# First-layer expert weights split during attention and kept in DRAM, an earlier batch tail, 39 tiles instead of 40

## The chip, the cores and the metric

The kernel runs on one core of a Trainium2 chip. The metric is the device time of one execution in microseconds (us). The kernel is written engine by engine: TensorE (PE), VectorE (DVE), ScalarE (ACT), GpSimd (POOL) and SyncE (SP) each have their own program, run in order, and meet only at semaphores. SP issues nearly all DMAs.

## What is computed

A gated cross-attention layer and a gated mixture of experts, over 8 batches of 512 tokens of width 256:

```python
x = x + tanh(g_xattn[0]) * xattn(layernorm(x), ctx, Wq, Wkv, Wout, bout)
x = x + tanh(g_ffn[0])   * ffn(layernorm(x), w_red, wg, w1, b1, w2, b2)

# xattn: 16 heads of 16; keys and values from concat(ctx, x); query i sees keys j <= i + 512
attn = softmax(where(mask, -inf, q @ k.T * 0.25)); out = (attn @ v) @ Wout + bout
# ffn: 8 experts; each token goes to the one with the highest gate
idx = argmax(softmax((x @ w_red) @ normalised(wg).T)); score = its gate
h = gelu(x @ w1[idx] + b1[idx]); y = h @ w2[idx] + b2[idx]; out = y * score
```

w1 is 8 x 256 x 1024 and w2 is 8 x 1024 x 256, both float32.

## The kernel before

**Stages.** `project` makes the parts of q, k and v and puts them into DRAM. `attend` does attention, and the routing of the tokens to experts. `experts` works through the sorted rows in tiles of 128 tokens. The stages follow one another; no engine starts on the next before all are through.

**Split weights.** Expert matmuls run on pairs of bfloat16: a float32 weight becomes its bfloat16 value (high) and the rest (low), and three matmuls stand for one product. w2 is split during attention: SP loads half an expert into one of two `stage` buffers, and GpSimd makes the pair (`split_w2`: a copy, L689, then a subtraction, L692) in quarters 1 and 3 of each batch. w1 is not split until attention is over, since its place `W1` in SBUF holds the q, k and v of attention (`Arena`) until then: SP loads w1 in four pieces (`load_w1`), ACT makes the high halves (`high_w1`, L406), and DVE and GpSimd the low ones (`low_w1`, L412), in between the last batch's tail. In `experts` a tile's own w1 pair (1 MB) is copied from `W1` to `wide` (`own_w1`, L1321), two tiles ahead; `TILES` = 40 tiles run whatever the counts are.

**A batch of attention** is 4 quarters q (4 heads each) of 16 sixteenths u. At (q, u) PE computes a head's scores with keys as rows (`key_scores`, into a ring of three PSUM banks `psS`), then for a later quarter the scores with queries as rows (`row_scores`, into a ring of two banks `psA`), then at odd u the product with the values (`values`). ACT takes exponentials of `psS` (L966), DVE takes the row maxima of `psA` (`maxima`, L721), and GpSimd clears the diagonals above the mask (`clear`, L680) after sixteenths 11 and 15. `ring.reused` gives the count to wait for before a bank is written again: with two banks, what goes in after `row_scores` u waits for the maxima of u - 1.

**A batch's tail** (output projection, layer norm, gating, ranks) runs woven into the next batch, at places written out by hand: `TAIL_ROW` and `TAIL_COL` for PE, `TAIL_DVE` for DVE, conditions on (q, u) for ACT. PE's steps 0 to 3 are `project_out`, 4 and 5 `hidden_rows`, 6 `reduced`, 7 `logits`, 8 `ranks`. Steps 0 to 3, 7 and 8 take a bank of the `psA` ring as an entry between the row scores. GpSimd does `divide`, `rstd` and `scatter` (an indirect DMA of the rows to their sorted places). The last batch's tail stands alone after attention. Then SP writes a block of padding rows behind each expert's rows (L646), and `experts` begins.

Of the kernel before, what the change touches and what calls it, by code (L numbers as in the profile page):

```python
# [5 lines left out]
F32 = mybir.dt.float32  # L6
BF16 = mybir.dt.bfloat16
# [6 lines left out]
P = 128  # L14
# [29 lines left out]
TILES = 40  # L44
# [347 lines left out]
def w1_views(c, w):  # L392

    n = 2 * KC * 2 * FF
    v = c["W1"][:, w * n:(w + 1) * n].rearrange("p (k a n) -> p k a n", a=2, n=FF)
    return v[:, :, 0, :], v[:, :, 1, :], c[f"wide{w % 2}"][:].rearrange("p (k n) -> p k n", n=FF)


def load_w1(sp, c, w1, w, w1_in):
    sp.dma_start(w1_views(c, w)[2], w1[2 * w:2 * w + 2].rearrange("e (k p) n -> p (e k) n", p=P)).then_inc(w1_in[w % 2], 16)  # L400


def high_w1(act, c, w, w1_in, w1_hi):
    hi, lo, t = w1_views(c, w)
    act.wait_ge(w1_in[w % 2], 16 * (w // 2) + 16)
    act.activation(hi, t, ACT.Copy).then_inc(w1_hi, 1)  # L406


def low_w1(eng, c, w, w1_hi):
    hi, lo, t = w1_views(c, w)  # L410
    eng.wait_ge(w1_hi, w + 1)
    return eng.tensor_tensor(lo, t, hi, ALU.subtract)  # L412


def attend(nc, c, ar, x, w1, b1, w2, parts_d, v_d, sums_d, inv_d, rows_d):
# [7 lines left out]
    with ExitStack() as s:  # L423
# [8 lines left out]
        stage = [sb(f"stage{p}", [P, FC * D // 2], F32) for p in range(2)]  # L432
# [50 lines left out]
        w2_in, w1_in = ([sem(f"{n}{p}") for p in range(2)] for n in ("w2_in", "w1_in"))  # L483
        w2_hi, w2_lo, w1_hi = sem("w2_hi"), sem("w2_lo"), sem("w1_hi")
        w1_lo = [sem(f"w1_lo{p}") for p in range(2)]
# [14 lines left out]
        passed_pool, passed_dve = sem("passed_pool2"), sem("passed_dve2")  # L500
# [23 lines left out]
        TAIL_ROW = {(1, 10): 0, (1, 12): 1, (1, 14): 2, (2, 0): 3, (3, 4): 7, (3, 12): 8}  # L524
        TAIL_COL = {(2, 12): 4, (2, 14): 5, (3, 1): 6}
# [37 lines left out]
        with nc.Block() as block:  # L563
            @block.sync
            def _(sp):
# [29 lines left out]

                sp.dma_start(b1n, b1.rearrange("e (c p) -> (e c) p", p=P)).then_inc(bias_in, 16)
# [4 lines left out]
                def body(b, first, last):  # L601
                    kind = (first, last)
                    for q in range(QUADS):
# [17 lines left out]
                        if q < 2:  # L621
                            wait(sp, w2_lo, 2 * b + q - 1)
                            sp.dma_start(stage[q][:].rearrange("p (k n) -> p k n", n=D),
                                         w2[bass.ds(b, 1), q * FF // 2:(q + 1) * FF // 2, :]
                                         .rearrange("a (k p) n -> p (a k) n", p=P)).then_inc(w2_in[q], 16)
# [8 lines left out]
                sp.wait_ge(row_out, 16 * NB * (B - 1))  # L634
# [16 lines left out]
            def _(pool):  # L651
# [30 lines left out]

                def split_w2(b, k):

                    v = c["W2"][:, bass.ds(b * (FC * 2 * D) + k * FC * D, FC * D)].rearrange("p (k a n) -> p k a n", a=2, n=D)
                    t = stage[k][:].rearrange("p (k n) -> p k n", n=D)
                    pool.wait_ge(w2_in[k], 16 * (b + 1))
                    pool.sem_inc(passed_pool, 1)
                    pool.tensor_copy(v[:, :, 0, :], t).then_inc(w2_hi, 1)  # L689
                    pool.wait_ge(w2_hi, 2 * b + k + 1)  # L690
                    pool.sem_inc(passed_pool, 1)
                    pool.tensor_tensor(v[:, :, 1, :], t, v[:, :, 0, :], ALU.subtract).then_inc(w2_lo, 1)  # L692
# [24 lines left out]
            def _(dve):  # L717
# [28 lines left out]
                def tail(tb, b, kind, name):  # L746
# [18 lines left out]
                    def stats(n):  # L765
                        ins = dve.bn_stats(st[:, n, :], row[:, n, 0:D])
# [75 lines left out]
                    return [lambda: x1(0), lambda: x1(1), lambda: x1(2), lambda: x1(3), token, lambda: stats(0), lambda: stats(1), lambda: stats(2),  # L842
                            lambda: stats(3), mean, scalars, logits, differ, candidates, least, one_hot, total, inverse,
# [3 lines left out]
                TAIL_DVE = ((1, 10), (1, 12), (1, 14), (2, 0), (2, 1), (2, 1), (2, 2), (2, 3), (2, 4), (2, 5), (2, 7), (3, 4),  # L847
                            (3, 5), (3, 6), (3, 7), (3, 8), (3, 9), (3, 10), (3, 11), (3, 12), (3, 13), (3, 14))
# [413 lines left out]
def experts(nc, c, b2, rows_d, out):  # L1262

    out_d = out.rearrange("b t d -> (b t) d")
    U = 4
# [270 lines left out]
```

## Time and profile before

| | |
|---|---|
| median of 3 runs | 1273.19 us (1273.0 to 1273.69) |
| profiled execution, its own time | 1272.85 us |
| its span, first to last instruction | 1271.1 us |
| PE / DVE / ACT / POOL busy, share of the span | 89% / 65% / 56% / 27% |
| mean granted clock of PE | 0.948 |
| attention with its steady tail, one batch | 91.5 us |
| last attention result read out | 949.0 us |
| first load of a tile's rows | 1027.9 us |

An execution's time contains what lies around the span (1.75 us here). In the rows, a form such as `128x1 f32<-128x896 f32` is partitions by elements of output and input; what stands in brackets is the idle time before an instruction and what ended it. Ends of PE's matmuls are modelled.

### The profile page before, as it was taken

To read this page: it belongs to the slowest core of one execution; us is meant where nothing else is said; L and a number is where in the kernel's file an instruction comes from. 1 tells how busy PE (TensorE), PEld (TensorE's weight loads), DVE (VectorE), ACT (ScalarE), POOL (GpSimd) and SP (SyncE) were. 2 spreads that over 40 slices of the span, in tenths; PEclk is the share of its full clock that TensorE was granted. 3 is DMA by queue.
4 is the path that set the end of the run, shared out by engine and by line. 5 is a ranking of instruction groups with operands and counts; after the bars stand their busy time and mean duration, and the time that the engine had idled before them with its cause. 6 is when DMAs were issued, how large, how long until landed. Compare 5 with 4: busy or idle time off the path is not lost. (4 is left out here: it accounts for less than half of the span.)

```text
span 1271.1 us, 28538 instructions
## 1 busy us (share of the span) xinstructions
PE 1126.5 (89%) x8626; PEld 621.8 (49%) x8627; DVE 831.1 (65%) x1405; ACT 712.0 (56%) x1585; POOL 344.6 (27%) x361
## 2 busy tenths in 40 slices
PE   4998897999999999999999999999971339999997
PEld 2656552333443443443444443443320239999996
DVE  5743327777777777778778778777601636666675
ACT  2554450767676676676676676667651424444443
POOL 5643340112322322322323223223231311111111
PEclk9999995999999999999999999999995569999999
DMA  4599951757666565664754845845114456656662
GB/s 137 220 313 267 370 223 65 113 94 117 124 96 123 112 97 123 119 104 107 125 101 102 142 78 110 135 77 112 28 39 156 145 206 223 245 218 232 239 231 102
DMA packets 96228, 189.67 MB, mean 149 GB/s; under 512 B 18029, under 2 KB 58799, under 8 KB 89904
## 3 DMA queue, kind: packets, MB, share of 16 engines
q1 hardware_dynamic: 92720, 180.56, 55.6%
q0 software_dynamic: 3456, 8.46, 2.5%
q8 instruction: 27, 0.44, 0.2%
q14 instruction: 25, 0.20, 0.1%
HBM read 95.95 MB, written 46.88 MB: 112 GB/s over the span
## 5 line engine op out<-in xcount | busy, mean ns | idle before, releaser
L721 DVE TENSOR_REDUCE nm<-psA 128x1 f32<-128x640 f32 (+3 forms) x512 | 514.2, 1020 | 151.2 <-PE psA L1009 144.2
L966 ACT ACTIVATE wide<-psS 128x512 f32<-128x512 f32 (+1 forms) x896 | 445.9, 574 | 189.4 <-PE psS L1025 187.5
L1025 PE MATMUL psS<-W 104*128 104x512 bf16 (+3 forms) x1024 | 288.5, 346 | 15.5 <-ACT wide L966 13.9
L1037 PE MATMUL psO<-wide,W 128*32 128x512 f32 (+3 forms) x2048 | 226.7, 526 | 1.7 <-POOL wide L680 1.6
L1007 PE MATMUL psA<-W 96*128 96x512 bf16 x512 | 201.7, 394 | 15.1 <-PEq L193 7.5
L680 POOL TENSOR_SCALAR_AFFINE_SELECT wide<-wide 128x512 f32<-128x512 f32 x128 | 78.4, 636 | 454.4 <-ACT wide L966 454.4
L1025 PEld LDWEIGHTS psS<-W 104*128 104x128 bf16 x1024 | 79.6, 98 | 229.4 <-ACT wide L966 188.1
L1359 ACT ACTIVATE g<-fH,b1T 128x128 f32<-128x128 f32 x320 | 91.6, 369 | 117.0 <-PE fH L1448 111.8
L1008 PE MATMUL psA<-W 96*128 96x128 bf16 (+3 forms) x512 | 156.9, 307 | 0.0
L1448 PE MATMUL fH<-hh,wide 128*128 128x128 bf16 x1920 | 121.8, 221 | 5.7 <-DVE hh L1385 5.7
L1448 PEld LDWEIGHTS fH<-hh,wide 128*128 128x128 bf16 x1920 | 115.1, 99 | 7.9 <-issue 6.2
L1009 PE MATMUL psA<-mask_q,identb 128*128 128x128 bf16 x512 | 115.0, 225 | 0.0
L1459 PE MATMUL fY<-W,gh 128*128 x640 | 111.4, 273 | 0.2
L1339 POOL DMA_INDIRECT out_dram<-res,ids x40 | 39.8, 995 | 203.7 <-DVE res L1409 202.1
L242 POOL TENSOR_TENSOR part<-rest,part 128x512 bf16<-128x512 f32 x48 | 63.9, 1337 | 94.3 <-ACT part L317 93.8
L1459 PE MATMUL fY<-W,gl 128*128 x320 | 87.2, 273 | 0.0
L278 DVE SCALAR_TENSOR_TENSOR rest<-psQ,part 128x512 f32<-128x512 f32 x48 | 31.9, 681 | 80.0 <-ACT part L310 74.2
L1009 PEld LDWEIGHTS psA<-mask_q,identb 128*128 128x128 bf16 x512 | 50.5, 99 | 66.2 <-issue 7.7
L1007 PEld LDWEIGHTS psA<-W 96*128 96x128 bf16 x512 | 50.0, 98 | 51.3 <-DVE nm L721 20.3
L1037 PEld LDWEIGHTS psO<-wide,W 128*32 128x32 f32 x2048 | 43.8, 108 | 53.6 <-issue 44.3
L1047 PE MATMUL psA<-wout,ot 128*128 128x256 f32 x128 | 37.8, 425 | 34.7 <-POOL ot L665 25.8
L1459 PEld LDWEIGHTS fY<-W,gh 128*128 128x128 bf16 x640 | 62.4, 98 | 9.8 <-issue 1.1
(158 smaller groups left out, 1178.8 us busy)
## 6 DMA issues: line engine op xcount, KB each, us to landing
wide<-W SPq DMA_DIRECT2D x40, 1024.0 KB
W<-qk_parts SPq DMA_DIRECT2D x192, 128.0 KB, 5.1
qk_parts<-part SPq DMA_DIRECT2D x16, 1152.0 KB, 6.8
v_quads<-vs SPq DMA_DIRECT2D x8, 2048.0 KB, 9.6
W<-v_quads SPq DMA_DIRECT2D x32, 512.0 KB, 7.1
W<-qk_parts SPq DMA_DIRECT2D x192, 64.0 KB, 4.5
stage<-in_L_ffn_w_dram SPq DMA_DIRECT2D x16, 512.0 KB, 3.8
wide<-in_L_ffn_w_dram SPq DMA_DIRECT2D x4, 2048.0 KB, 7.9
```

The source lines that it names most:

```text
L242: pool.tensor_tensor(part[p][hf][:, 2, k * 512:(k + 1) * 512], rest[u % 2][:], part[p][hf][:, 1, k * 512:(k + 1) * 512], ALU.subtract).the ...
L680: pool.affine_select(out=diagonal, in_=diagonal, compare_op=ALU.is_ge, fill=0.0, base=0, pattern=[[0, HQ], [1, P]], channel_multiplier=-1) ...
L721: dve.tensor_reduce(nm[q % 2][:, i, h:h + 1], ps[:, 0:TM + (i + 1) * P], AX.X, ALU.max, negate=True).then_inc(row_read, 1)
L966: act.activation(pr[g % 2][:, h, 512 * k:512 * k + width(bank)], psS[cols_r.bank(kind, "exp", q, u, k)][:, 0:width(bank)], ACT.Exp).then_i ...
L1007: pe.matmul(ps[:, 0:TM], mine, ks[q][0:SROWS, h, 0:TM], start=True, stop=True)
L1008: pe.matmul(ps[:, TM:nk], mine, ks[q][0:SROWS, h, TM:nk], start=True, stop=False)
L1009: pe.matmul(ps[:, nk - P:nk], c["identb"][:], c["mask_q"][:], start=False, stop=True).then_inc(row_done, 1)
L1025: ins = pe.matmul(ps[:, at:at + nq], ks[q][0:SROWS + MROWS, h, kb * P:(kb + 1) * P], qs[q][0:SROWS + MROWS, h, q0:T], start=True, stop=True)
L1037: ins = pe.matmul(psO[32 * h:32 * h + 32, q0:T], vq[q][:, kb, h, :], pr[g % 2][:, h, at:at + T - q0], start=kb == 0, stop=kb == KB - 1)
L1359: ins = act.activation(g[r % 2][:, f, :], psH[2 * (r % 2) + j][:, k, :], ACT.Gelu, bias=b1T[:, bass.ds(e * FC + f, 1)])
L1448: ins = pe.matmul(psH[2 * p + j][:, k, :], own[p][:, kc, a, f * P:(f + 1) * P], hh[p][:, kc, b, :], start=n == 1, stop=n == 3 * KC)
L1459: ins = pe.matmul(psY[p][:, 0:D], (gl if b else gh)[p][:, f, :], W2[:, bass.ds(at + (f * 2 + a) * D, D)], start=f == 0 and m == 0, stop=f ...
```

## The change

GpSimd splits w1 too, during attention. SP loads a piece of weights in each quarter (`load_weights`: two of w1, then two of w2); GpSimd splits it in the quarter after; the finished pair of w1 goes to a DRAM tensor `w1s_d` (`store_w1`) out of a place in `W2` that the last expert's w2 fills only at the end. Tiles load their w1 pair from DRAM. The w1 work after attention is gone. The tail's places in the next batch are moved forward, DVE's statistics stand between the projections, and `scatter` comes before the quarter's `clear`. SP waits for the scattered rows at another place: before, for all but the last batch's, ahead of the last `repack`; now for every batch's, ahead of the padding writes. There are 39 tiles.

```diff
-TILES = 40
+TILES = 39
...
-        TAIL_ROW = {(1, 10): 0, (1, 12): 1, (1, 14): 2, (2, 0): 3, (3, 4): 7, (3, 12): 8}
-        TAIL_COL = {(2, 12): 4, (2, 14): 5, (3, 1): 6}
+        TAIL_ROW = {(1, 9): 0, (1, 11): 1, (1, 13): 2, (1, 15): 3, (2, 14): 7, (3, 3): 8}
+        TAIL_COL = {(2, 8): 4, (2, 10): 5, (2, 12): 6}
...
+                def load_weights(b, q):
+
+                    wait(sp, w_lo, 4 * b + q - 1)
+                    sp.sem_inc(passed_sp, 1)
+                    if q < 2:
+                        src = w1[bass.ds(b, 1), q * P:(q + 1) * P, :].rearrange("a p n -> p (a n)")
+                        sp.dma_start(stage[q][:], src).then_inc(stage_in[q], 16)
+                    else:
...
+                def store_w1(b, k):
+
+                    sp.wait_ge(w_lo, 4 * b + k + 1)
+                    sp.sem_inc(passed_sp, 1)
+                    sp.dma_start(w1s_d[bass.ds(b, 1), :, k].rearrange("a p s n -> p (a s) n"), w1p[k]).then_inc(w1_st[k], 16)
...
-                        if q < 2:
-                            wait(sp, w2_lo, 2 * b + q - 1)
...
+                        load_weights(b, q)
+                        if q in (1, 2):
+                            store_w1(b, q - 1)
...
                 sp.wait_ge(pv_done, 4 * B * QUADS)
-                sp.wait_ge(row_out, 16 * NB * (B - 1))
                 repack(B * QUADS - 1, QUADS - 1)
                 collect(B - 1)
                 spread(B - 1)
-                for w in range(4):
-                    if w >= 2:
-                        sp.wait_ge(w1_lo[w - 2], 1)
-                    load_w1(sp, c, w1, w, w1_in)
-
+                for k in range(KC):
+                    sp.wait_ge(w1_st[k], 16 * E)
+                sp.wait_ge(row_out, 16 * NB * B)
                 sp.wait_ge(pad_ready, 1)
...
+                def split(hi, lo, t, loaded, k, n):
+
+                    pool.wait_ge(stage_in[k], loaded)
+                    pool.sem_inc(passed_pool, 1)
+                    pool.tensor_copy(hi, t).then_inc(w_hi, 1)
+                    pool.wait_ge(w_hi, n)
+                    pool.sem_inc(passed_pool, 1)
+                    pool.tensor_tensor(lo, t, hi, ALU.subtract).then_inc(w_lo, 1)
...
                     for q in range(QUADS):
-                        if q in (1, 3):
-                            split_w2(b, q // 2)
+                        if q == 0 and not first:
+                            split_w2(b - 1, 1)
+                        elif q in (1, 2):
+                            split_w1(b, q - 1)
+                        elif q == 3:
+                            split_w2(b, 0)
                         if q == 2 and not first:
                             rstd(b - 1)
+                        if q == 3 and not first:
+                            scatter(b - 1)
                         clear(b, kind, q, 2)
                         clear(b, kind, q, 3)
                         if q == 0 and not first:
                             divide(b - 1)
                         if q == 3 and not first:
-                            scatter(b - 1)
                             pool.wait_ge(row_out, 16 * NB * b)
 
                 iterate(pool, body)
+                split_w2(B - 1, 1)
                 divide(B - 1)
-                low_w1(pool, c, 1, w1_hi).then_inc(w1_lo[1], 1)
...
-                    return [lambda: x1(0), lambda: x1(1), lambda: x1(2), lambda: x1(3), token, lambda: stats(0), lambda: stats(1), lambda: stats(2),
-                            lambda: stats(3), mean, scalars, logits, differ, candidates, least, one_hot, total, inverse,
+                    return [lambda: x1(0), lambda: stats(0), lambda: x1(1), lambda: stats(1), lambda: x1(2), lambda: stats(2),
+                            lambda: x1(3), token, lambda: stats(3), mean, scalars, logits, differ, candidates, least, one_hot, total, inverse,
                             score, ranks, slot_sum, slot_ints]
...
-                TAIL_DVE = ((1, 10), (1, 12), (1, 14), (2, 0), (2, 1), (2, 1), (2, 2), (2, 3), (2, 4), (2, 5), (2, 7), (3, 4),
-                            (3, 5), (3, 6), (3, 7), (3, 8), (3, 9), (3, 10), (3, 11), (3, 12), (3, 13), (3, 14))
+                TAIL_DVE = ((1, 9), (1, 10), (1, 11), (1, 12), (1, 13), (1, 14), (1, 15), (2, 0), (2, 0), (2, 1), (2, 4), (2, 14),
+                            (2, 15), (3, 0), (3, 0), (3, 1), (3, 2), (3, 2), (3, 2), (3, 3), (3, 4), (3, 5))
...
-                    if k == 0:
-                        low_w1(dve, c, 0, w1_hi).then_inc(w1_lo[0], 1)
-                    if k == 11:
-                        low_w1(dve, c, 2, w1_hi)
...
-                low_w1(dve, c, 3, w1_hi)
...
-                                    if (q, u) in ((2, 9), (2, 10)):
-                                        normal(b - 1, u - 9)
+                                    if (q, u) in ((2, 5), (2, 6)):
+                                        normal(b - 1, u - 5)
...
-                                    if (q, u) == (3, 7):
+                                    if (q, u) == (3, 0):
                                         gates(b - 1)
...
-                for w in range(3):
-                    high_w1(act, c, w, w1_in, w1_hi)
...
-        own = [c[f"wide{p}"][:, 0:WIDE // 2].bitcast(BF16).rearrange("p (k a n) -> p k a n", a=2, n=FF) for p in range(2)]
+        own = [c["W1"][:, p * WIDE:(p + 1) * WIDE].rearrange("p (k a n) -> p k a n", a=2, n=FF) for p in range(2)]
...
-                    at = sp.value_load(c["tile_w"][0:1, bass.ds(t, 1)], min_val=0, max_val=(E - 1) * WIDE)
                     wait(sp, h_done, 2 * (t - 1))
-                    sp.dma_start(own[r % 2].rearrange("p k a n -> p (k a n)"), W1[:, bass.ds(at, WIDE)]).then_inc(own_in[r % 2], 16)
+                    sp.sem_inc(passed_sp, 1)
+                    e = expert_of(sp, t)
+                    sp.dma_start(own[r % 2].rearrange("p k a n -> p (k a n)"),
+                                 w1s_d[bass.ds(e, 1)].rearrange("a p k s n -> p (a k s n)")).then_inc(own_in[r % 2], 16)
```

`split_w1(b, k)` calls `split` on `w1p[k]` after the store of the expert before; `split_w2` calls it on the w2 halves, and for the last expert waits for all stores of w1.

## Rows read from the trace of the kernel before

**Rows 1.** The page, 40 slices of the span, tenths busy.

```profile
PE   4998897999999999999999999999971339999997
```

**Rows 2.** Windows, one steady batch: busy us (instructions), clock, DMA share, GB/s.

```profile
670.36:761.90 91.54, 89.31 (x639) 38.36 (x638) 71.16 (x108) 62.56 (x129) 26.13 (x30) 1.00 0.61 111
```

**Rows 3.** Waits, four steady batches (487.29 to 853.43): total us, times, longest.

```profile
PEld psA L1007 <- DVE nm L721: 5.7, 12, 0.8
```

**Rows 4.** Timeline of PE, quarter 1: sixteenth 14, third projection, sixteenth 15.

```profile
808.17 0.34 PE L1025 MATMUL psS<-W 104*128 104x256 bf16 x2
808.35 0.38 PE L1007 MATMUL psA<-W 96*128 96x512 bf16 x1
...
808.79 1.08 PE L1047 MATMUL psA<-wout,ot 128*128 128x256 f32 x4
809.71 0.33 PE L1025 MATMUL psS<-W 104*128 104x256 bf16 x2
810.13 0.39 PE L1007 MATMUL psA<-W 96*128 96x512 bf16 x1
...
810.73 0.53 PE L1037 MATMUL psO<-wide,W 128*32 128x384 f32 x4
```

**Rows 5.** Timeline of DVE, the same stretch: the maxima of sixteenth 14.

```profile
808.99 1.09 DVE L721 TENSOR_REDUCE nm<-psA 128x1 f32<-128x896 f32 x1 [0.75 <-PE psA L1009]
```

**Rows 6.** Timelines of POOL and DVE, two places where they overlap.

```profile
890.98 1.04 POOL L689 CAST W<-stage 128x1024 bf16<-128x1024 f32 x1
891.11 0.94 DVE L729 TENSOR_TENSOR mp<-nm,mp 128x16 bf16<-128x16 f32 x1
...
987.51 7.93 POOL L412 TENSOR_TENSOR W<-wide,W 128x4096 bf16<-128x4096 f32 x1 [13.34 <-ACT W L406]
...
991.11 4.36 DVE L761 CAST row<-tokf 128x4 int32<-128x4 f32 x1
```

**Rows 7.** Timeline of POOL where quarter 3 begins: the clears, then a split.

```profile
833.79 1.22 POOL L680 TENSOR_SCALAR_AFFINE_SELECT wide<-wide 128x512 f32<-128x512 f32 x2 [3.66 <-ACT wide L966]
834.97 1.04 POOL L689 CAST W<-stage 128x1024 f32 x1
836.28 2.12 POOL L692 TENSOR_TENSOR W<-stage,W 128x1024 f32 x1 [0.27 <-POOL W L689]
```

**Rows 8.** Timeline from the last attention result to the first tile.

```profile
948.44 0.60 ACT L989 ACTIVATE raw<-psO 128x512 f32<-128x512 f32 x1 [2.44 <-PE psO L1037]
...
954.01 0.51 SPq L579 DMA_DIRECT2D pk<-raw  x1
954.03 2.34 POOL L662 TENSOR_TENSOR xres<-xres,boutb 128x1024 f32<-128x1024 f32 x1 [1.57 <-DMA sorted_rows<-row,slots]
...
970.18 25.66 SPq L400 DMA_DIRECT2D wide<-in_L_ffn_w_dram  x4
971.69 2.48 POOL L665 TENSOR_TENSOR ot<-pk,hT 128x512 f32<-128x512 f32 x2 [15.32 <-DMA hT<-inv_sums]
974.22 3.78 PE L1047 MATMUL psA<-wout,ot 128*128 128x256 f32 x8 [25.84 <-POOL ot L665]
...
997.12 0.38 DVE L774 BATCH_NORM_AGGREGATE mv<-st 128x2 f32<-128x6 f32 x4
...
1012.95 0.34 DVE L838 CAST slots<-slot 128x1 uint32<-128x1 f32 x4
...
1013.83 8.13 SPq L646 DMA_DIRECT2D sorted_rows<-pad  x8
...
1027.93 0.36 SPq L1327 DMA_DIRECT2D frow<-sorted_rows  x1
```

**Rows 9.** Chain that ended last, in the expert stage: start, us, what.

```profile
1045.98 2.62 PE fY L1459 x24
...
1252.53 2.68 PE fY L1459 x24
```

**Rows 10.** Groups by line, the page and lines by form: busy, mean ns of one, idle before.

```profile
L721 DVE TENSOR_REDUCE nm<-psA 128x1 f32<-128x640 f32 (+3 forms) x512 | 514.2, 1020 | 151.2 <-PE psA L1009 144.2
...
L671 POOL DMA_INDIRECT sorted_rows<-row,slots x32 | 35.6, 1114 | 23.7 <-DVE slots L838 15.1 <-issue 8.6
```

More of the change, by code:

```diff
@@ L389, in _, with attend @@
                 batches(pe, body)
[L392 to L415, printed above, removed]
+def attend(nc, c, ar, x, w1, b1, w2, parts_d, v_d, w1s_d, sums_d, inv_d, rows_d):
     N_M = 2
@@ L431, in attend @@
         pr = [c[f"wide{p}"][:].rearrange("p (h n) -> p h n", h=HQ) for p in range(2)]
-        stage = [sb(f"stage{p}", [P, FC * D // 2], F32) for p in range(2)]
+        stage = [sb(f"stage{p}", [P, FF], F32) for p in range(2)]
+        w1p = [c["W2"][:, ((E - 1) * KC + k) * 2 * FF:((E - 1) * KC + k + 1) * 2 * FF].rearrange("p (s n) -> p s n", s=2)
+               for k in range(KC)]
         nm = [sb(f"nm{p}", [P, NB, HQ], F32) for p in range(2)]
@@ L481, in attend @@
         psO = s.enter_context(nc.psum_tensor("psO", [P, 512], F32))
-        w2_in, w1_in = ([sem(f"{n}{p}") for p in range(2)] for n in ("w2_in", "w1_in"))
-        w2_hi, w2_lo, w1_hi = sem("w2_hi"), sem("w2_lo"), sem("w1_hi")
-        w1_lo = [sem(f"w1_lo{p}") for p in range(2)]
+        stage_in = [sem(f"stage_in{p}") for p in range(2)]
+        w_hi, w_lo = sem("w_hi"), sem("w_lo")
+        w1_st = [sem(f"w1_st{k}") for k in range(KC)]
         bias_in = sem("bias_in")
@@ L594, in spread @@
                             sp.dma_start(hT[DH * h:DH * (h + 1), k, :], inv_d[o:o + 1, :].to_broadcast([DH, T])).then_inc(r_in, 16)
+                def load_weights(b, q):
[5 more added lines that the diff above has]
+                    else:
+                        src = w2[bass.ds(b, 1), (q - 2) * FF // 2:(q - 1) * FF // 2, :].rearrange("a (k p) n -> p (a k) n", p=P)
+                        sp.dma_start(stage[q - 2][:].rearrange("p (k n) -> p k n", n=D), src).then_inc(stage_in[q - 2], 16)
+                def store_w1(b, k):
+                    sp.wait_ge(w_lo, 4 * b + k + 1)
+                    sp.sem_inc(passed_sp, 1)
+                    sp.dma_start(w1s_d[bass.ds(b, 1), :, k].rearrange("a p s n -> p (a s) n"), w1p[k]).then_inc(w1_st[k], 16)
                 sp.dma_start(b1n, b1.rearrange("e (c p) -> (e c) p", p=P)).then_inc(bias_in, 16)
@@ L681, in clear, with split_w1 @@
                                            pattern=[[0, HQ], [1, P]], channel_multiplier=-1).then_inc(cleared, 1)
+                def split(hi, lo, t, loaded, k, n):
[5 more added lines that the diff above has]
+                    pool.tensor_tensor(lo, t, hi, ALU.subtract).then_inc(w_lo, 1)
+                def split_w1(b, k):
+                    wait(pool, w1_st[k], 16 * b)
+                    split(w1p[k][:, 0, :], w1p[k][:, 1, :], stage[k][:], 32 * b + 16, k, 4 * b + k + 1)
                 def split_w2(b, k):
+                    if isinstance(b, int) and b == E - 1:
+                        pool.wait_ge(w1_st[k], 16 * E)
                     v = c["W2"][:, bass.ds(b * (FC * 2 * D) + k * FC * D, FC * D)].rearrange("p (k a n) -> p k a n", a=2, n=D)
[L686 to L692, printed above, removed]
+                    split(v[:, :, 0, :], v[:, :, 1, :], stage[k][:].rearrange("p (k n) -> p k n", n=D), 32 * b + 32, k, 4 * b + k + 3)
                 def body(b, first, last):
@@ L765, in stats @@
                     def stats(n):
+                        dve.wait_ge(row_read, rows_r.count(b, kind, name, n))
                         ins = dve.bn_stats(st[:, n, :], row[:, n, 0:D])
@@ L1259, in _, with experts @@
                 pe.transpose(ps[0:GD, 0:E], wgn[:], c["ident"][0:E, 0:E]).then_inc(tr, 1)
-def experts(nc, c, b2, rows_d, out):
+def experts(nc, c, b2, w1s_d, rows_d, out):
     out_d = out.rearrange("b t d -> (b t) d")
@@ L1293, in experts @@
                              "y_done", "y_sum", "res_done", "passed_pool3"))
+        passed_sp = sem("passed_sp3")
         def tiles(eng, body):
@@ L1298, in tiles @@
                 body(0, r)
-            with eng.Fori(1, TILES // U - 1) as i:
+            with eng.Fori(1, TILES // U) as i:
                 for r in range(U):
                     body(i, r)
-            for r in range(U):
-                body(TILES // U - 1, r)
+            for t in range(TILES - U + 1, TILES):
+                body(t // U, t % U)
         def ahead(i, r, k):
             i, r = (i + 1, r + k - U) if r + k >= U else (i, r + k)
-            return None if isinstance(i, int) and i >= TILES // U else (i, r)
+            return None if isinstance(i, int) and U * i + r >= TILES else (i, r)
         def expert_of(eng, t):
@@ L1343, in _ @@
                 for r in range(U):
-                    pool.wait_ge(stored[r], 16 * (TILES // U))
+                    pool.wait_ge(stored[r], 16 * ((TILES + U - 1 - r) // U))
             @block.scalar
@@ L1429, in _ @@
                 tiles(dve, body)
-                result(TILES // U - 1, U - 1)
+                result((TILES - 1) // U, (TILES - 1) % U)
             @block.tensor
@@ L1489, in build @@
     v_d = nc.dram_tensor("v_quads", (B, P, QUADS * KB * HQ * 32), F32, kind="Internal").ap()
+    w1s_d = nc.dram_tensor("w1_split", (E, P, KC, 2, FF), BF16, kind="Internal").ap()
     sums_d = nc.dram_tensor("sums", (HEADS, T), F32, kind="Internal").ap()
@@ L1510, in build @@
             c[f"wide{p}"] = s.enter_context(nc.sbuf_tensor(f"wide{p}", [P, HQ * 1024], F32))
-        attend(nc, c, ar, x, w1, b1, w2, parts_d, v_d, sums_d, inv_d, rows_d)
-        experts(nc, c, b2, rows_d, out)
+        attend(nc, c, ar, x, w1, b1, w2, parts_d, v_d, w1s_d, sums_d, inv_d, rows_d)
+        experts(nc, c, b2, w1s_d, rows_d, out)
 _INS = ['x', 'ctx_1024', 'g_xattn', 'g_ffn', 'L0_xattn_Wq', 'L0_xattn_Wkv', 'L0_xattn_Wout', 'L0_xattn_bout',
```

10 lines of the change are left out of this document (3 added, 7 removed).

## Prediction

> **What bounds the kernel now.** First the slices of the page, which show where PE is not full. It is at nine tenths or more through attention (from slice 8) and again in the expert stage; between them lies a hole of four slices at 7, 1, 3 and 3 tenths [rows 1]. Next the windows, one steady batch of attention at a time: 91.54 us, of which PE works 89.31, at the full clock [rows 2]. Four batches in a row agree to 0.01 us. So PE bounds a batch and idles 2.2 us of it. An instruction that makes PE wait is paid for in full once those 2.2 us are the wrong ones to hide in, and moving PE's own tail work gains nothing. The waits name DVE's maxima as one of the things PE stands for: 5.7 us in four batches, before row scores that want a `psA` bank back [rows 3]. In the hole no engine is full; the timeline gives its chain, from the last attention result (948.44 + 0.60 = 949.04) to the first load of a tile's rows at 1027.93 [rows 8]. The expert stage is PE without a gap: 37 tiles lie between the first and the last of the outputs shown, 206.55 us, 5.58 each [rows 9].
>
> **The hole: repack.** SP waited, ahead of the last repack, until the batch before was scattered. GpSimd's next work began 1.57 us after its last scatter, at 954.03, and SP's first repack copy at 954.01 [rows 8]: the same event. Without that wait the copy can go out at about 949.2 (0.15 after the read-out, an estimate): -4.8. GpSimd's last w2 split (1.04 + 2.12 with 0.27 between [rows 7]) and the addition of 2.34 now go ahead of `divide`; they are over at about 953, and `divide` waits for DMAs until 17.7 after the repack's start (971.69 less 954.01), so they are covered; uncovered they would cost 3.4.
>
> **The hole: w1.** From the product `ot` at 971.69 to the end of the mean at 997.50 pass 25.81 us [rows 8]. Without the w1 work in between (loads of 25.66 us are running there, and low halves stand on DVE and GpSimd) it is `ot` 2.48, four projections at the clock of that stretch, twice 3.78, then addition, token copy, last statistics and mean, about 1.7 by their usual lengths: 11.7, so -14.1. The 15.8 us from there to the slots (end 1013.29) hold nothing of w1 that was last, and stay.
>
> **The hole: padding.** Before, padding went out beside the scatter, and from slots to first tile load passed 14.64 us. Now SP waits for the last scatter to land before the first of eight padding writes. In sequence: four scatters, 1.11 each with some 0.3 between and 0.4 ahead [rows 10], 5.7; landing 1.57; the first pad's address 1.0 (8.13 over 8); the writes 8.13; and from their end to the first tile load at most 5.97 as before (1027.93 less 1021.96), of which I take 5.2, because the last scatter, not the padding, ended it then. That is 21.6, +7.0. If the wait costs nothing it is 0; at 5.97 it is +7.8. The hole in all: -4.8 - 14.1 + 7.0 = -11.9.
>
> **A tile less:** -5.6. The own w1 pair now comes from DRAM. Four 2 MB loads from DRAM took 25.66 us in all [rows 8], so 1 MB takes about 3.2, well inside a tile. Nothing added.
>
> **Attention: the projections at odd sixteenths.** A projection put in after row scores u takes the bank of u - 1, so it waits for the maxima of u - 1. Take the new place (1, 15). Row scores 14 began at 808.35; their maxima ended at 810.08, and PE went on in the freed bank at 810.13: the bank is free 1.78 after the row scores began [rows 4, 5]. PE comes sooner: 0.44 for those scores (to 808.79), 0.18 for the keys of 15 (as 808.17 to 808.35), 0.60 for its row scores (810.13 to 810.73), 1.22. It waits 0.56. The other three, worked in the same way, wait 0.42, 0.30 and 0.07. Against that, the wait of 0.25 at 810.13 goes (there since 809.89). Net +1.1 a batch; the bounds are 0 and 1.6.
>
> **Attention: GpSimd's splits against DVE's small steps.** A small subtraction on DVE took 0.94 us where it asked during GpSimd's CAST; it ended at 892.05, the CAST at 892.02. The token copy took 4.36 and ended at 995.47, GpSimd's subtraction at 995.44 [rows 6]. Such steps wait until GpSimd's instruction is through. The maxima read PSUM and don't. The page "SBUF — State Buffer" of the Trainium skill, section "Who interferes with whom", says so: a DVE instruction with two SBUF inputs, or in a two-port mode, fully blocks behind a GpSimd instruction that reads SBUF, while one that reduces does not contend. Both rows above agree with it; by it alone the sum would be the one here.
>
> Today splits come in quarters 1 and 3 and meet nearly nothing of the tail. Now there is one at the start of every quarter: CAST 1.18 after the clears begin, the subtraction from 2.49 to 4.61 after [rows 7]. At (2, 0) stands the token copy. By the new order it asks some 1.3 into the subtraction, waits about 0.8 (between 0 and 2.1), and with statistics and mean behind it the maxima of (2, 1) and (2, 2) come late; PE loses 0.45. At (2, 15) to (3, 1) stand `differ`, `candidates` and `one_hot`, like the subtraction of the row with both inputs in SBUF. With row scores 14 of quarter 2 at zero, maxima 15 end at 3.66, so `differ` asks at 3.70; the CAST runs 3.61 to 4.65, the subtraction 4.92 to 7.05. From there DVE is a chain: four maxima of 1.02 [rows 10] and eight small steps of about 0.2, and each bank PE wants next is behind it. Row scores 4 of quarter 3 need maxima 3. PE alone would be there at 8.9; DVE is through at 11.7 if GpSimd's CAST goes first, 10.7 if `differ` does, 9.8 if nothing blocked. These are my own sums of row lengths. Today the same steps cost PE about 0.75 elsewhere. So +2.2, +1.2 or +0.3; first and second are 0.1 us apart, and I take the middle, +1.7.
>
> **Attention: the rest.** ACT's `normal` moves to (2, 5) and (2, 6), where each sixteenth has two exponentials of 512; PE then waits for banks about 0.4 (0 to 0.8). `rstd` stands behind a split of 3.4 us on GpSimd but is ready before (2, 4). The stores and the second load a quarter sit on SP ahead of the shift of the next quarter, 0.5 each; the shift lands some 2 us ahead of need today, and PE now gets there later: 0, at most 1 a batch. Scatter ahead of the clears is done before sixteenth 11: 0.
>
> Six full batches of 1.1 + 0.45 + 1.7 + 0.4 = 3.65 are +21.9; the last batch has no row scores after (2, 7), so 1.95: **+23.9**. Sum: -11.9 - 5.6 + 23.9 = **+6.4**. The profiled execution's own time is 1272.85, 0.34 under the median: 1279.3, I say **1279**.
>
> **Rivals.**
> *Nothing blocks (faster).* If DVE's steps slip between GpSimd's instructions, or the delay fits in DVE's idle time, a batch costs 1.1 + 0.3 + 0.4 = 1.8: +12.3 in all, net -5.2, 1268. For it: DVE is 78% busy in a batch, so it has room. Against: the collisions are by order, and recur in every batch. The point at which it decides is 2.6 us a batch (17.5 less 1.95, over six).
> *The tail stays hidden (much faster).* PE's waits only change places within the 2.2 us it idles already; attention stays, net -17.5, 1256. Against: the `psA` waits follow from two banks.
> *GpSimd first in every batch.* 4.15 a batch, 26.9 in all, net +9.4, 1282.5; with a late shift of up to 1 us a batch, 1289.
> *DRAM pairs too slow.* If the 1 MB took over two tiles' room, every tile would grow; at 3.2 against 5.58 us I give it 3 in 100.
>
> **How the numbers follow.** Forecast with its two orders (1275 to 1284): 0.50. Nothing blocks: 0.24. The tail stays hidden: 0.11. Worse than both orders: 0.12. DRAM: 0.03. The range 1260 to 1288 leaves out most of the second rival and the far ends. Within 0.2% (1270.6 to 1275.7) is about what a measurement here cannot tell from no change: it takes the edges of the forecast and of the first rival, 0.13. Faster 0.32, slower 0.55.
>
> **What would show it.** Right: a steady batch of about 95 us with PE's busy time as before; PE waiting at L1047 for DVE in quarter 1; L793, L800 or L808 and the token copy far over 0.2 us, ending with a split; the hole about 67 us long, repack right after the read-out, padding after the last scatter. Wrong: a batch under 94 us, or a chain in the expert stage that holds DMAs of the own pair.

## The result, and the profile after

The changed kernel takes 1285.45 us (median of 4 runs, 1283.45 to 1286.31) against 1273.44 of the kernel before beside it: 1.008 times as long, with a 95% interval of 1.0056 to 1.0105. It is slower, by 0.8%. Its profiled execution takes 1283.45, with a span of 1281.7; that of before 1272.85 and 1271.1. The sum below is made between these two: +10.6.

The page of the changed kernel, 40 slices in tenths, PE's busy share and the granted clock:

```profile
PE   4989887999999999999999999999995319999997
...
PEclk9999995999998999998999998999998659999999
```

The hole has shrunk from four slices below nine tenths to three against [rows 1]. But inside attention, where PE is busy throughout, the clock row now has an 8 in every sixth slice. Six slices are 192 us, two batches.

Windows of two neighbouring steady batches, cut at ACT's copy of the row maxima (the shift) in quarter 3 (length and busy us of PE, PEld, DVE, ACT and POOL with instruction counts, then granted clock, DMA share, GB/s):

```profile
498.61:596.63 98.02, 93.19 (x639) 38.67 (x638) 73.67 (x108) 62.44 (x128) 32.34 (x34) 0.97 0.65 126
596.63:693.47 96.84, 92.01 (x639) 38.39 (x638) 73.65 (x108) 62.34 (x129) 32.35 (x34) 0.98 0.65 127
```

Against [rows 2] a batch is 5.3 or 6.5 us longer, and the two lengths alternate. PE's idle time (length less busy) is 4.8 in both, 2.2 before. The other part is new: the same 639 instructions keep PE busy for 2.7 to 3.9 us more, and the mean clock is 0.97 or 0.98 where it was 1.00.

Waits of PE over four such batches (498.61 to 888.13: us in total, times, longest):

```profile
PE psA L1006 <- DVE nm L727: 8.0, 8, 1.1
PE psA L1046 <- DVE nm L727: 4.6, 12, 0.5
PE psS L1024 <- ACT wide L968: 4.3, 12, 0.4
PE psA L1078 <- DVE nm L727: 1.7, 4, 0.4
```

L1046 are the projections: three of four a batch wait long enough to be listed, 1.15 us in all; four were forecast, one of them at 0.07. L1006 (row scores) and L1078 (ranks) wait at one place, the start of quarter 3. This is its timeline, all engines (start, us, engine, operation, in brackets the idle time before it and what ended it):

```profile
575.21 0.18 DVE L800 TENSOR_TENSOR dif<-lg,lmax 128x32 f32<-128x32 f32 x1
575.30 1.04 POOL L678 CAST W<-stage 128x1024 f32 x1
575.31 1.07 DVE L802 TENSOR_TENSOR eq<-lg,lmax 128x32 f32<-128x32 f32 x1
...
576.61 2.13 POOL L681 TENSOR_TENSOR W<-stage,W 128x1024 f32 x1 [0.28 <-POOL W L678]
577.04 1.75 DVE L807 SCALAR_TENSOR_TENSOR cand<-eq,eiota 128x32 f32<-128x32 f32 x1
...
579.79 0.18 DVE L815 TENSOR_TENSOR oh<-cand,cmin 128x32 bf16<-128x32 f32 x1
...
579.93 0.39 PE L1006 MATMUL psA<-W 96*128 96x512 bf16 x1 [1.13 <-DVE nm L727]
...
581.03 0.19 PE L1078 MATMUL psA<-oh,before 128*128 128x32 bf16 x1 [0.44 <-DVE nm L727]
...
582.73 0.61 PE L1006 MATMUL psA<-W 96*128 96x512 bf16 x1 [0.89 <-DVE nm L727]
```

`eq` ends with the CAST (576.38 and 576.34), `cand` with the subtraction (578.79 and 578.74): 1.07 and 1.75 us for steps of 0.18. The maxima behind them come late, and PE stands (waits idle) for 1.13, 0.44 and 0.89. The last line shows what happens next: the product of 512 columns that took 0.39 at 579.93 takes 0.61. The granted clock has fallen from 2.4 to 1.2 GHz. By windows, the stretch behind the stands and the one after it:

```profile
582.75:588.50 5.75, 5.75 (x20) 1.72 (x21) 2.40 (x10) 1.99 (x4) 1.11 (x1) 0.50 1.06 260
588.50:595.00 6.50, 6.50 (x42) 2.56 (x41) 4.92 (x7) 4.28 (x10) 2.88 (x3) 0.98 0.36 130
```

The clock was 1.00 from 578.60 to 581.80 and 0.50 from 581.90 on: it fell as the stand of 0.89 began, behind the other two. In the batch before it was 1.00 up to 486.25 and 0.50 from 486.35, 0.4 after the stand of 0.89 had ended there.

For 5.75 us PE works without a gap at 0.50 of its clock. At the full clock the same would take half, so 2.9 us are lost there, by estimate; in every second batch the stretch is shorter and the loss 1.7.

The hole, from the last attention result to the first tile's rows:

```profile
983.14 0.60 ACT L991 ACTIVATE raw<-psO 128x512 f32<-128x512 f32 x1 [2.44 <-PE psO L1036]
...
1001.50 2.48 POOL L656 TENSOR_TENSOR ot<-pk,hT 128x512 f32<-128x512 f32 x2 [13.83 <-DMA hT<-inv_sums]
...
1004.03 5.93 PE L1046 MATMUL psA<-wout,ot 128*128 128x256 f32 x16 [20.95 <-POOL ot L656]
...
1011.31 0.38 DVE L781 BATCH_NORM_AGGREGATE mv<-st 128x2 f32<-128x6 f32 x4
...
1026.33 0.34 DVE L845 CAST slots<-slot 128x1 uint32<-128x1 f32 x4
...
1031.44 0.96 POOL L662 DMA_INDIRECT sorted_rows<-row,slots  x1 [0.30 <-issue]
...
1035.07 8.69 SPq L637 DMA_DIRECT2D sorted_rows<-pad  x8
...
1046.44 0.37 SPq L1329 DMA_DIRECT2D frow<-sorted_rows  x1
```

Against [rows 8]: attention ends 34.7 later (983.74 less 949.04), the hole is 62.7 long where it was 78.9 (-16.2), and from the first tile load to the end of the span pass 235.3 instead of 243.2 (-7.9). These are the +10.6. So all three stages went the way that was forecast, and each by more.

### The profile page after: what moved, and what is told of

It is laid out like the page before. It is cut to its first block and busy times, and to the rows that moved or that the text cites. A ratio compares the mean times of both kernels' runs of the same rounds, so it can differ in the third digit from the quotient of the medians.

```text
span 1281.7 us, 28599 instructions
## 1 busy us (share of the span) xinstructions
PE 1135.2 (89%) x8552; PEld 616.7 (48%) x8553; DVE 824.0 (64%) x1393; ACT 693.4 (54%) x1572; POOL 381.3 (30%) x391
## 5 line engine op out<-in xcount | busy, mean ns | idle before, releaser
L1024 PE MATMUL psS<-W 104*128 104x512 bf16 (+3 forms) x1024 | 291.5, 349 | 12.8 <-ACT wide L968 11.2
L1036 PE MATMUL psO<-wide,W 128*32 128x512 f32 (+3 forms) x2048 | 229.7, 532 | 1.6 <-POOL wide L671 1.6
L1006 PE MATMUL psA<-W 96*128 96x512 bf16 x512 | 204.6, 400 | 23.1 <-DVE nm L727 15.4
L1024 PEld LDWEIGHTS psS<-W 104*128 104x128 bf16 x1024 | 78.9, 98 | 227.1 <-ACT wide L968 165.5
L1361 ACT ACTIVATE g<-fH,b1T 128x128 f32<-128x128 f32 x312 | 88.9, 368 | 112.3 <-PE fH L1450 108.3
L1450 PE MATMUL fH<-hh,W 128*128 128x128 bf16 x1872 | 119.6, 221 | 4.5 <-DVE hh L1387 4.5
L1450 PEld LDWEIGHTS fH<-hh,W 128*128 128x128 bf16 x1872 | 112.9, 99 | 6.7 <-issue 5.1
L1461 PE MATMUL fY<-W,gh 128*128 x624 | 108.5, 273 | 0.0
L242 POOL TENSOR_TENSOR part<-rest,part 128x512 bf16<-128x512 f32 x48 | 63.9, 1336 | 94.6 <-ACT part L317 94.1
L1006 PEld LDWEIGHTS psA<-W 96*128 96x128 bf16 x512 | 50.5, 99 | 60.6 <-DVE nm L727 28.8
L681 POOL TENSOR_TENSOR W<-stage,W 128x1024 bf16<-128x1024 f32 (+1 forms) x32 | 68.1, 2130 | 7.0 <-POOL W L678 7.0
L1007 PEld LDWEIGHTS psA<-W 96*128 96x128 bf16 x512 | 51.7, 101 | 27.6 <-issue 3.5
```

The costliest lines, as they stand in the source:

```text
L681: pool.tensor_tensor(lo, t, hi, ALU.subtract).then_inc(w_lo, 1)
L1006: pe.matmul(ps[:, 0:TM], mine, ks[q][0:SROWS, h, 0:TM], start=True, stop=True)
L1007: pe.matmul(ps[:, TM:nk], mine, ks[q][0:SROWS, h, TM:nk], start=True, stop=False)
L1024: ins = pe.matmul(ps[:, at:at + nq], ks[q][0:SROWS + MROWS, h, kb * P:(kb + 1) * P], qs[q][0:SROWS + MROWS, h, q0:T], start=True, stop=True)
L1036: ins = pe.matmul(psO[32 * h:32 * h + 32, q0:T], vq[q][:, kb, h, :], pr[g % 2][:, h, at:at + T - q0], start=kb == 0, stop=kb == KB - 1)
L1361: ins = act.activation(g[r % 2][:, f, :], psH[2 * (r % 2) + j][:, k, :], ACT.Gelu, bias=b1T[:, bass.ds(e * FC + f, 1)])
```

## Experiments

Each ratio below is to the kernel before on the same chip. Differences in us from the changed kernel are between medians of different chips, on which the kernel before took 1271.67 to 1273.44. Theory: attention's loss comes from the tail's new places, through the two collisions of the forecast, and PE's clock falls because of the standing that they cause.

**Only the tail's places taken back.**

```
-TAIL_ROW = {(1, 9): 0, (1, 11): 1, (1, 13): 2, (1, 15): 3, (2, 14): 7, (3, 3): 8}
-TAIL_COL = {(2, 8): 4, (2, 10): 5, (2, 12): 6}
+TAIL_ROW = {(1, 10): 0, (1, 12): 1, (1, 14): 2, (2, 0): 3, (3, 4): 7, (3, 12): 8}
+TAIL_COL = {(2, 12): 4, (2, 14): 5, (3, 1): 6}
```

TAIL_DVE, `normal` (at (2, 9) and (2, 10)), `gates` (at (3, 7)) and the scatter (behind the clears) follow.

> The changed kernel with only the batch tail put back to the sixteenths it had before (PE, DVE, ACT, and the scatter behind the clears); the w1 splits during attention, the DRAM pairs and the 39 tiles stay. Theory (the tail's new places cost the attention stage its 34.7 us): a steady batch of 91.5 to 92.2 us at the full clock, attention's last result at 949 to 953, time 1251 to 1256. Rival A (the cost comes from the added splits, stores and loads, wherever the tail is): a batch stays at 95 or more, time 1275 or more. In between, each has its share.

1252.51 us (ratio 0.9834, 0.981 to 0.9858). One of its batches, by windows:

```profile
555.67:647.28 91.61, 89.36 (x639) 38.40 (x637) 71.08 (x108) 62.52 (x129) 32.36 (x34) 1.00 0.68 134
```

This batch is as long as before, with all of GpSimd's new splits (32.36 against 26.13 us busy) and the new stores in it. So rival A falls: the added traffic and splits cost a batch nothing that shows. Not every batch is like it: in three of the six the clock fell once in quarter 3, for some 1.6 us each (before: in one of the six), and attention ended at 953.66, 0.7 above the range. In the second profile of the best version below, with the same places and no such fall, it ended at 948.08. The tail's places cost 33 us, and without them the change gains 1.7%.

**The split of quarter 3 behind the scatter.** In GpSimd's program:

```
-                        elif q == 3:
-                            split_w2(b, 0)
                         if q == 2 and not first:
                             rstd(b - 1)
                         if q == 3 and not first:
                             scatter(b - 1)
+                        if q == 3:
+                            split_w2(b, 0)
```

> The changed kernel with one order turned round on GpSimd: in quarter 3 the scatter comes first and the w2 split behind it, so that the split lies after DVE's small steps. Everything else is as changed. Theory (the split blocks DVE's small steps at the start of quarter 3; PE stands twice for about 1 us, and its clock falls after that): no small step of DVE in quarter 3 over 0.4 us, granted clock at 1.00 through the quarter, a batch of 93.0 to 94.0 us, attention 18 to 26 us shorter than in the changed kernel, time 1259 to 1268. Rival B (the early place of logits, ranks and the small steps costs by itself, or the clock falls on its own): a batch of 96 or more and a time of 1278 or more.

1265.07 us (0.9931, 0.991 to 0.9952): 20.4 us less than the changed kernel. A batch by windows:

```profile
562.12:656.22 94.10, 90.29 (x639) 38.23 (x638) 71.29 (x107) 62.23 (x129) 32.35 (x34) 1.00 0.67 131
```

And the same place of quarter 3 in its timeline:

```profile
569.91 0.18 DVE L802 TENSOR_TENSOR eq<-lg,lmax 128x32 f32<-128x32 f32 x1
...
571.07 0.18 DVE L807 SCALAR_TENSOR_TENSOR cand<-eq,eiota 128x32 f32<-128x32 f32 x1
...
573.24 0.38 PE L1006 MATMUL psA<-W 96*128 96x512 bf16 x1
...
575.85 0.39 PE L1006 MATMUL psA<-W 96*128 96x512 bf16 x1 [0.89 <-DVE nm L727]
...
577.10 1.06 PE L1036 MATMUL psO<-wide,W 128*32 128x512 f32 x8
```

The small steps are 0.18 again and the stand of 1.13 is gone; that of 0.44, ahead of the ranks, is 0.26. The clock is 1.00 over the whole batch, though the wait of 0.89 is still there. PE's idle time falls by 1.0 a batch (4.8 to 3.8), its busy time by 1.7 or 2.9: the larger part of what the split cost was the clock.

**Only the projections at even sixteenths.**

```
-TAIL_ROW = {(1, 9): 0, (1, 11): 1, (1, 13): 2, (1, 15): 3, (2, 14): 7, (3, 3): 8}
+TAIL_ROW = {(1, 10): 0, (1, 12): 1, (1, 14): 2, (2, 0): 3, (2, 14): 7, (3, 3): 8}
```

Their additions and statistics on DVE follow.

> The changed kernel with the four projections and their additions moved from sixteenths 9, 11, 13, 15 of quarter 1 to 10, 12, 14 and to 0 of quarter 2, as before; the rest of the tail stays early. Theory (a projection at an odd sixteenth waits for the bank of the maxima just ahead): 0.7 to 1.6 us a batch less, time 1276 to 1281. Rival C (PE loses there only what it would idle anyway): 1284 to 1287.

1272.42 us (0.9991, 0.9979 to 1.0002), 13.0 less than the changed kernel and 3.6 below the range of the theory. A batch:

```profile
562.07:657.67 95.60, 91.43 (x639) 38.16 (x638) 74.96 (x107) 63.00 (x128) 32.35 (x34) 0.98 0.67 129
```

The shorter of the two lengths went from 96.84 to 95.60: 1.2, as expected. The longer, 98, does not occur any more: in this batch the clock is 0.50 from 578.10 to 581.40 only, behind the stand of 0.89, as in the shorter of the two kinds before. Why the longer kind is gone stays open. This was the part that the expectation lacked.

**Only the tail's end taken back.**

```
-TAIL_ROW = {(1, 9): 0, (1, 11): 1, (1, 13): 2, (1, 15): 3, (2, 14): 7, (3, 3): 8}
+TAIL_ROW = {(1, 9): 0, (1, 11): 1, (1, 13): 2, (1, 15): 3, (3, 4): 7, (3, 12): 8}
```

The small steps from the logits on, `gates` and the scatter follow.

> The changed kernel with the tail's last part (logits, ranks, the small steps between them, the exponential, the scatter) put back to the late sixteenths of quarter 3; projections, statistics, normalisation and the hidden rows stay early, GpSimd's splits stay where they are. Theory: the loss of quarter 3 goes and that of the odd projections and of the normalisation stays: a batch of 92.5 to 94.0 us at the full clock, time 1257 to 1268. Rival A (splits and traffic as such): 1278 or more.

1264.69 us (0.9935, 0.9915 to 0.9955). A batch:

```profile
561.58:655.12 93.54, 90.17 (x639) 38.37 (x638) 71.10 (x107) 62.28 (x128) 32.33 (x34) 1.00 0.66 132
```

It removes the same 21 us as the turned order of the split did, by the other side of the collision. Either the split or the small steps may start quarter 3, not both.

**Useless work in the stand.** Ahead of the row scores of (3, 3):

```
+if (q, u) == (3, 3) and not first:
+    wait(pe, col_read, cols_r.reused(b, kind, "exp", 3, 4, 0))
+    for _ in range(5):
+        pe.matmul(psS[cols_r.bank(kind, "exp", 3, 4, 0)][:], qs[aq][0:SROWS, ah, 0:P],
+                  ks[aq][0:SROWS, ah, 0:512], start=True, stop=True)
```

> The changed kernel with useless work added: at sixteenth 3 of quarter 3, where PE stands for 1.13 us for DVE's maxima, PE first computes five products of 512 columns into the score bank that is free and written next (some 1.07 us in all); nothing reads them. Nothing is taken away. Theory (PE's clock falls because of that standing): the clock keeps its upper level through quarter 3, the stretch that takes 27.9 to 29.1 us in the changed kernel takes 25.8 to 26.6, and the kernel gets 8 to 18 us faster by working more, 1267 to 1278. Rival (the clock falls for another reason, as the narrow products of the ranks, or the later waits): no gain or up to 1 us a batch lost, 1284 to 1292.

1274.32 us (1.0011, 0.9997 to 1.0025): five products more a batch, nothing less, and 11.1 us faster than the changed kernel. Windows of the stretch from the shift of quarter 2 to that of quarter 3, in two batches, which in the changed kernel takes 27.9 or 29.1 at 0.94 or 0.88:

```profile
467.82:495.75 27.93, 26.55 (x176) 10.29 (x175) 20.68 (x36) 15.56 (x33) 9.83 (x11) 0.94 0.58 124
564.65:590.96 26.31, 24.93 (x176) 9.94 (x175) 20.58 (x36) 15.56 (x32) 9.82 (x11) 1.00 0.66 131
```

PE's timeline in the second:

```profile
576.02 1.25 PE L1128 MATMUL psS<-W 96*128 96x512 bf16 x5
577.11 0.38 PE L1006 MATMUL psA<-W 96*128 96x512 bf16 x1
...
578.17 0.19 PE L1078 MATMUL psA<-oh,before 128*128 128x32 bf16 x1 [0.40 <-DVE nm L727]
...
579.86 0.39 PE L1006 MATMUL psA<-W 96*128 96x512 bf16 x1 [0.89 <-DVE nm L727]
```

The row scores start when they did, behind the same late maxima; only PE does not stand ahead of them. In five of the six batches the stretch takes 26.31 at the full clock, in one the clock falls behind the 0.89. So the stand of 1.13 was what made the clock fall, in five batches of six. A batch at the full clock is 95.2 here and 94.1 without the split: the standing itself, about 1.1, stays.

**The padding beside the last scatter.**

```
-  sp.wait_ge(row_out, 16 * NB * B)
+  sp.wait_ge(row_out, 16 * NB * (B - 1))
   sp.wait_ge(pad_ready, 1)
```

> The changed kernel with one wait weakened: ahead of the eight padding writes SP waits only until the rows of the batch before the last are stored, as the kernel before did ahead of its last repack; the padding then goes out beside the last scatter. Theory: from the slots to the first load of a tile's rows it takes 14.6 us as before, not the 19.8 of the changed kernel: 5 us less, time 1279 to 1282. Rival (the padding only changes places with another wait, or the scatter beside it takes longer by as much): 1284 to 1287.

1277.65 us (1.0039, 1.0025 to 1.0052): 7.8 less than the changed kernel, 1.35 below the range of the theory. Its timeline:

```profile
1026.45 0.34 DVE L845 CAST slots<-slot 128x1 uint32<-128x1 f32 x4
...
1027.41 8.75 SPq L637 DMA_DIRECT2D sorted_rows<-pad  x8
...
1039.55 0.37 SPq L1329 DMA_DIRECT2D frow<-sorted_rows  x1
```

From the slots' end to the first load 12.8 us, against 19.8. It is also less than the 14.64 of before: there the fourth scatter took 4.56 us with the last low half of w1 on DVE beside it; here each takes 0.96 to 1.11. Whether the low half was the cause was not tried.

**40 tiles instead of 39.**

```
-TILES = 39
+TILES = 40
```

The loop over tiles ends one round earlier, and four tiles follow it.

> The changed kernel with 40 tiles instead of 39; their pairs of w1 still come from DRAM. Theory (a tile is one steady period of PE, and the DRAM loads are hidden): 5.4 to 5.6 us more, 1290 to 1292. Rival (the last tile runs in time that the kernel's end takes anyway): 1285 to 1288.

1290.85 us (1.0136, 1.0109 to 1.0163): 5.4 more, one period of a tile.

**The early tail with the three faults mended** (split behind the scatter, even sixteenths, padding early).

> The early tail without its measured faults: the changed kernel with the split of quarter 3 behind the scatter, the four projections at even sixteenths, and the padding beside the last scatter. Theory (each term is its own: 2.7 to 3.9 us a batch for the split, 1.2 for the projections, 7.8 once for the padding): a steady batch of 92.7 to 93.2 us at the full clock, time 1247 to 1252, so that the early tail is still 3 to 7 us behind the old one of 1244.5, for the normalisation and the ranks that PE waits for. Rival (what the early tail costs is those faults alone): a batch of 91.5 and 1240 to 1246.

1249.17 us (0.9813, 0.9787 to 0.9838). A batch by windows:

```profile
557.79:650.70 92.91, 89.75 (x639) 37.94 (x638) 72.51 (x107) 62.92 (x129) 32.40 (x34) 1.00 0.69 132
```

PE's waits over four of its batches (464.87 to 836.53; total us, times, longest):

```profile
PE psA L1006 <- DVE nm L727: 6.0, 12, 0.9
PE psS L1024 <- ACT wide L968: 2.9, 8, 0.4
PE psO L1036 <- POOL wide L671: 1.2, 4, 0.3
PE psA L1078 <- DVE nm L727: 1.0, 4, 0.3
```

Batch and time lie in the theory's ranges, and its rival, a batch of 91.5, falls. The terms add: 94.10 less 92.91 is 1.19 for the projections, with the clock at its upper level in both. 1.37 a batch stay against [rows 2]; row scores stand for maxima 1.5 a batch, 0.9 of it right behind the ranks.

**Old tail and early padding together:** the first edit and that of the padding.

> Both at once: the batch tail at its old sixteenths and the padding beside the last scatter, with the w1 splits during attention, the DRAM pairs and 39 tiles. If the two add up: 1252.5 less 5, 1246 to 1249, faster than both kernels by 2%. If the old places had already taken what the padding wait costs: 1251 to 1254.

1244.45 us (0.9765, 0.9738 to 0.9793). That is 8.1 below the old places alone, so the two add, with the 7.8 that the padding gave and not the 5 that the range of 1246 to 1249 was made with. And once more, unchanged, beside the last experiment:

> The version with the old tail and the early padding once more, unchanged, beside the one with two added products: 1242 to 1246, with one to three of six batches at 93.2 us.

1241.55 us (0.9754, 0.9736 to 0.9772), a little under its range, and no batch of its profile at 93.2. This version is 2.4% faster than the kernel before. In its first profile two of six batches were longer than the rest; windows of the stretch from quarter 2 to 3 in two batches:

```profile
372.42:396.86 24.44, 24.06 (x171) 10.49 (x170) 17.38 (x28) 16.37 (x35) 6.54 (x8) 1.00 0.64 122
463.95:490.03 26.08, 25.70 (x171) 10.76 (x170) 17.43 (x28) 16.48 (x35) 6.56 (x8) 0.93 0.59 112
```

PE's timeline around the logits in the first of them, and then in the second:

```profile
384.35 0.39 PE L1023 MATMUL psS<-W 104*128 104x512 bf16 x1 [0.34 <-ACT wide L967]
...
385.11 1.05 PE L1069 MATMUL psA<-wgT,redT 16*128 16x8 f32 x8
...
387.02 1.06 PE L1035 MATMUL psO<-wide,W 128*32 128x512 f32 x8
...
475.88 0.39 PE L1023 MATMUL psS<-W 104*128 104x512 bf16 x1 [0.33 <-ACT wide L967]
...
476.64 1.05 PE L1069 MATMUL psA<-wgT,redT 16*128 16x8 f32 x8
...
478.55 1.81 PE L1035 MATMUL psO<-wide,W 128*32 128x512 f32 x8
```

The steps ahead of the fall are the same to 0.02 us in both; once the clock falls behind them (1.06 becomes 1.81) and once it doesn't.

**Two useless products ahead of those logits.** In the version with old tail and early padding, between the two key scores of (3, 4):

```
+if (q, u, k) == (3, 4, 1) and a and not first:
+    wait(pe, row_read, rows_r.reused(b, kind, "max", 3, 4))
+    for _ in range(2):
+        pe.matmul(psA[rows_r.bank(kind, "max", 3, 4)][:, 0:512], qs[0][0:SROWS, a[1], 0:P],
+                  ks[0][0:SROWS, a[1], 0:512], start=True, stop=True)
```

> The version with the old tail and the early padding, with useless work added once a batch: at sixteenth 4 of quarter 3, where PE stands 0.34 us for an exponential just ahead of the logits' eight products of 8 columns, PE computes two products of 512 columns (some 0.43 us) into the bank that it writes next. Theory (the clock fell there in one batch of six before, and in two of six with the old tail, after the stand of 0.34 and 1.05 us of narrow products): no batch at 93.2, each at 91.5 to 91.7, so up to 4 us less in an execution, 1240 to 1244. Rival (the fall has another cause, or two products are too few): some batches still at 93.2, and 1244 to 1246.

1241.20 us (0.9747, 0.9729 to 0.9764), all six batches at 91.5. But its neighbour without the products had all six at 91.5 to 91.6 too, and 1241.55. So it is inconclusive: the products cost nothing that shows (the stretch stays at 24.44), and whether they keep the clock up can't be said.

## Why the prediction was right, and where its sizes were off

The forecast was 1279 and slower, by a loss in attention that outweighs hole and tile. That is what happened, and 1285.45 lies inside the range of 1260 to 1288. It lies above the 1275 to 1284 of the forecast's own two orders, though: the outcome was the one called worse than both orders. The terms, in us:

| term | predicted | measured | from |
|---|---|---|---|
| odd projections, a batch | 1.1 | 1.2 | 94.10 less 92.91 |
| start of quarter 3, a batch, standing | 1.7 (0.3 of it without any blocking) | 1.0 for the blocking | idle 4.8 less 3.8 |
| the same, clock | not in the sum | 1.7 or 2.9 | busy 92.01 or 93.19 less 90.29 |
| token copy and ACT's `normal`, a batch | 0.45 + 0.4 | 1.4 with all the rest | 92.91 less 91.54 |
| last batch | 1.95 | 0.0 | 95.61 from the last shift before it to the read-out, both kernels |
| attention in all | +23.9 | +34.7 | read-outs |
| repack | -4.8 | -4.9 | read-out to `ot`: 22.65 to 17.76 |
| w1 out of the tail | -14.1 | -15.6 | `ot` to end of mean: 25.81 to 10.19 |
| mean to slots | 0 | -0.8 | 15.79 to 14.98 |
| padding after the scatter | +7.0 | +5.1 | slots to first load: 14.64 to 19.77 |
| a tile less | -5.6 | -7.9 | expert stage |

**The step that was mis-sized is the start of quarter 3.** The prediction had the mechanism: `eq` and `cand`, with two SBUF inputs each, end with the CAST and the subtraction. The section "Who interferes with whom" of the Trainium skill's page "SBUF — State Buffer" states that a DVE instruction with two SBUF inputs contends with a GpSimd instruction that reads SBUF; these rows agree. The prediction priced only the standing, and wrote "with PE's busy time as before". PE's busy time was not as before. Standing and clock together are 2.7 to 3.9, where 1.7 was taken. Without the clock a batch would have cost 1.2 + 1.0 + 1.4 = 3.6, the 3.65 of the sum, but by luck in part: the standing was taken 0.7 too large and the rest 0.55 too small. With the clock it is 5.3 to 6.5.

**The two orders were not there.** The prediction took the middle between GpSimd's CAST first and `differ` first. In each of the six full batches `dif` asks 0.1 ahead of the CAST and goes first, at 0.18 us. For that order the prediction's own figures are 1.2, or 0.9 above the 0.3 without blocking, and 1.0 was measured. The two lengths of a batch, which look like two orders, are one order with the clock at the lower level for a shorter or a longer time.

**The token copy** asked later than worked out, took 0.67 instead of a blocked 0.95, and no wait of PE follows from it. Even at 1.42, in the version with even sixteenths, it cost nothing that stands out of the rest.

**The last batch** cost nothing. Up to its last shift it lost 1.9, as forecast; from there to the read-out it got back as much (27.97 before, 26.11 after), which was not in the sum. For the larger part that is the clock: over this stretch it was 0.94 before and 1.00 after, and in the second profile of the best version, whose tail is at the old places, 1.00 and 26.84. The changed kernel with the early padding had a fall there, and took 27.43. The other 0.7 may be that the final quarter no longer holds ranks and logits; that was not tried. Such a fall comes in one execution and not in another, so a part of this gain was luck.

**The hole** came out 4.3 better. The four projections took 5.93 us for 16 products, not twice 3.78 for 8, because the clock came up while they ran (0.50 up to 1008.50, 1.00 from 1008.60). The padding was summed to 21.6 from slots to first load, and took 19.8: up to the first padding write 8.4 against 8.3, the writes 8.7 against 8.1, and from their end to the load 2.7 where 5.2 was taken. Without the wait it takes 12.8, not the 14.64 of before, so the wait itself is worth 7.0 (7.8 in the medians); that this is the figure of the sum is chance.

**The tile** is right at 5.4; the expert stage gained another 2.4. The first result leaves 0.8 sooner after the first load (22.6 against 23.4), the rest is the pace: 5.52 a tile between the first and the last but one of the results, 5.56 before. Why the pace is better was not tried.

Of the rivals, "nothing blocks" fell by `eq` and `cand`, "the tail stays hidden" by the waits at L1046, "DRAM pairs too slow" by the expert stage. "GpSimd first in every batch" named about the right time, 1282.5, by a mechanism that never occurred. Errors of both signs, 10.8 too little in attention and 6.6 too little gain behind it, left the sum of 1279.3 at 4.2 below the profiled execution; that they cancel so far is luck.

## What to carry to other kernels

Price a stand of PE twice: by its own length, and by the stretch behind it that may then run at half the clock; here the second was the larger. Before small DVE steps with two SBUF inputs are moved, lay GpSimd's long instructions beside the new places; turning round two lines in GpSimd's program gave back 20 us. And when an edit bundles a gain with a reordering, time the gain with the old order: here the kernel was 33 us faster without the earlier tail.

## What the runs showed of the hardware

PE's clock fell in steady batches that hold no stand longer than 1.14 us. In all six full batches of the changed kernel it fell behind stands of 1.13 and 0.44 us, sometimes before and sometimes after a third of 0.89. With the split moved, stands of 0.26 and 0.89 stayed and the clock was 1.00. In the best version it fell, in two batches of six, after a stand of 0.34 and eight products of 8 columns (1.05 us). In each it fell to the lower of its two levels (0.50 in the window above; 0.61 instead of 0.38 for 512 columns), and came back while PE worked without a gap. The Trainium skill, page "TensorE: Matmul & The Clock Gate", Part 1, gives the same two levels, 1.2 and 2.4 GHz, set by how busy the engine has been; the rows agree. That five products that nobody reads made the kernel 11 us faster is that rule seen from its other side.

The same instructions at the same distances were followed by a fall in one batch and not in the next, so the sequence alone does not decide it. These falls, worth 1.6 us each, are likely a part of the spread between executions of one kernel: the best version ran between 1238.78 and 1245.04, its profiled execution with two falls took 1244.52, and the one without 1240.34.
